# First stage's transfers respaced; GpSimd adds the last 512 keys' mask in attention, heads run batch by batch, that step's products join the next

### What does this kernel compute?

```python
x = layernorm(src) * (1.0 + scale) + shift
q, k, v = (heads(x @ W + b) for W, b in ((Wq, bq), (Wk, bk), (Wv, bv)))
scores = einsum('bhqd,bhkd->bhqk', q / sqrt(32), k) + attention_bias
scores = where(src_mask, -inf, scores)
ctx = einsum('bhqk,bhkd->bhqd', softmax(scores), v)
```

### Which lines change?

The mask of the last 512 keys is written out in the first stage as 0 or -1e30 in bfloat16 and added to the bias by GpSimd, five tiles ahead, so that TensorE has no mask product in a tile's fourth step. The value products of that step are issued in the next step, ahead of that step's own. Heads run batch by batch, and one mask buffer is reloaded between the batches, group by group. In the first stage v is stored in one piece per partition, and the mask's transfers and the store of the modulated rows are issued at other places in a chunk. A semaphore is shared by the stages.

```diff
 # first stage, SyncE
-            store_rows(0)
             for n in range(N):
                 b, c = divmod(n, NC)
+                store_rows(n)
                 if n + 2 < N:
                     load_x(n + 2)
-                wait_apart(sp, mask_turned, (n + 1) * NS, sp_gate)
-                sp.dma_start(mask8_tiles[n], mask8[:, :, :].bitcast(BF16)).then_inc(mask_stored, 16)
-                if n + 1 < N:
-                    sp.dma_start(mask_in[:, :, :], mask_tiles[n + 1]).then_inc(mask_loaded, 16)
                 for j in range(2 * KD):
...
-                    if j == 1 and n + 1 < N:
-                        store_rows(n + 1)
+                    if j == 2:
+                        wait_apart(sp, mask_turned, (n + 1) * (2 * NS), sp_gate)
+                        sp.dma_start(mask8_tiles[n], mask8[:, :, :].bitcast(BF16)).then_inc(mask_stored, 16)
+                        sp.dma_start(mask_add_tiles[n], mask_add[:, :, :]).then_inc(mask_stored, 16)
+                        if n + 1 < N:
+                            sp.dma_start(mask_in[:, :, :], mask_tiles[n + 1]).then_inc(mask_loaded, 16)
 # first stage, VectorE
-                dve.tensor_copy(mask8[:, part, :], mask_in[:, part, :], saturate=False).then_inc(mask_turned, 1)
+                dve.tensor_copy(mask8[:, part, :], mask_in[:, part, 0:S - BANK], saturate=False).then_inc(mask_turned, 1)
+                dve.tensor_scalar(mask_add[:, part, :], mask_in[:, part, S - BANK:S], MASKED, None, ALU.mult
+                                  ).then_inc(mask_turned, 1)
 # first stage, ScalarE's queue
-                        act.dma_start(v_tiles[n], v_out.rearrange("p h s t v -> p h (s t v)")).then_inc(v_stored, 16)
+                        act.dma_start(v_tiles[n], v_out.rearrange("p h s t v -> p (h s t v)")).then_inc(v_stored, 16)
 # attention, GpSimd
+            def add_mask(t):
+
+                q, b, w = t % NQ, t // (H * NQ), t % RING
+                if t == 0:
+                    pool.wait_ge(first_mask, 32)
+                if t // NQ % H == 0 and (q % U == 0 and t or t == 1):
+                    pool.wait_ge(group_mask[q // U], 32 * (b + 1))
+                pool.wait_ge(bias_loaded[w], (t // RING + 1) * 16)
+                pool.tensor_tensor(scores[w][:, LAST:S], scores[w][:, LAST:S], mask_add[:, q, :], ALU.add
+                                   ).then_inc(masked, 1)
+
+            for t in range(MASK_AHEAD):
+                add_mask(t)
+            for t in range(TILES):
+                if t + MASK_AHEAD < TILES:
+                    add_mask(t + MASK_AHEAD)
+                for c in range(1, NCK):
+                    pool.wait_ge(copied, t * NCK + c + 1)
+                    pool.tensor_tensor(low[t % 2][:, c, :], probs[t % 2][:, c, :], top[t % 2][:, c, :], ALU.subtract
+                                       ).then_inc(pool_low, 1)
 # attention, VectorE
+                if c == NCK - 1:
+                    dve.wait_ge(masked, t + 1)
                 wait_apart(dve, qk_done, t * NCK + c + 1, dve_gate)
 # attention, TensorE
                 if scoring:
                     s_out, q_in, k_in, m_in = scores_ahead(h, i)
-                    pe.matmul(s_out[:, :], q_in, k_in, start=True, stop=False)
+                    score = pe.matmul(s_out[:, :], q_in, k_in, start=True, stop=m_in is None)
+                    if m_in is None:
+                        score.then_inc(qk_done, 1)
                 for out, source in blocks[1:]:
                     last_turn = pe.transpose(out, source, ident[:, :])
                 if turning:
                     last_turn.then_inc(transposed, 1)
-                if adding:
+                place = (i + SB) % NCK
+                if adding and place == 0:
+                    contexts(h, i - 1)
+                if adding and place < NCK - 1:
                     contexts(h, i)
-                if scoring:
+                if scoring and m_in is not None:
                     pe.matmul(s_out[:, :], mask_diag[:, :], m_in, start=False, stop=True).then_inc(qk_done, 1)
 # attention, SyncE: order of the heads, and the mask between the batches
+                    if batch_ends and q % U == U - 1:
+                        wait_apart(sp, masked, hd * NQ + q + 1, sp_gate)
+                        load_mask(sp, b + 1, q + 1 - U, q + 1, group_mask[q // U])
...
-            head(0, 0, True, False)
-            head(0, 1, False, False)
-            with sp.Fori(1, H - 1) as h:
-                for b in range(B):
-                    head(h, b, False, False)
-            head(H - 1, 0, False, False)
-            head(H - 1, 1, False, True)
+            for b in range(B):
+                head(b, 0, 0, first=b == 0)
+                head(b, 1, 1)
+                with sp.Fori(1, H // 2 - 1) as pair:
+                    for side in range(2):
+                        head(b, pair * 2 + side, side)
+                head(b, H - 2, 0)
+                head(b, H - 1, 1, last=b == B - 1, batch_ends=b < B - 1)
```

More of the change, by code:

```diff
@@ L100, in make_identity, with project_phase @@
                        pattern=[[-1, P]], channel_multiplier=1).then_inc(s_ident, 1)
-def project_phase(nc, S, B, io, xada_dram, ada_dram, q2_dram, k2_dram, v_dram, mask8_dram):
+def project_phase(nc, sp_gate, S, B, io, xada_dram, ada_dram, q2_dram, k2_dram, v_dram, mask8_dram, mask_add_dram):
     NC = S // CH
@@ L117, in project_phase @@
     k_tiles = k2_dram.rearrange("t (b g p) (c n) -> b g c p t n", b=B, p=P, n=CH)
-    v_tiles = v_dram.rearrange("n h p v -> n p h v")
+    v_tiles = v_dram.rearrange("n p h v -> n p (h v)")
     mask_tiles = io["mask"].rearrange("b one (c s p) k -> (b one c) p s k", s=NS, p=P)
     mask8_tiles = mask8_dram.rearrange("(n s p) k -> n p s k", s=NS, p=P)
+    mask_add_tiles = mask_add_dram.rearrange("(n s p) k -> n p s k", s=NS, p=P)
     with ExitStack() as ctx:
@@ L155, in project_phase @@
         mask_in = sb("a_mask_in", [P, NS, S], U8)
-        mask8 = sb("a_mask8", [P, NS, S], F8)
+        mask8 = sb("a_mask8", [P, NS, S - BANK], F8)
+        mask_add = sb("a_mask_add", [P, NS, BANK], BF16)
         with nc.sbuf_tensor("a_w_ada", [P, KD, 2 * D], F32) as w_ada:
@@ L178, in project_phase @@
         mask_loaded, mask_turned, mask_stored = sem("a_mask_loaded"), sem("a_mask_turned"), sem("a_mask_stored")
-        sp_gate, dve_gate = sem("a_sp_gate"), sem("a_dve_gate")
+        dve_gate = sem("a_dve_gate")
         N_NORM = 2 * NS + 2 + NS
@@ L234, in _ @@
             sp.wait_ge(v_stored, 16 * N)
-            sp.wait_ge(mask_stored, 16 * N)
+            sp.wait_ge(mask_stored, 32 * N)
         @block.gpsimd
@@ L357, in turn_mask @@
                     if n:
-                        wait_apart(dve, mask_stored, n * 16, dve_gate)
-                dve.tensor_copy(mask8[:, part, :], mask_in[:, part, :], saturate=False).then_inc(mask_turned, 1)
+                        wait_apart(dve, mask_stored, n * 32, dve_gate)
+                dve.tensor_copy(mask8[:, part, :], mask_in[:, part, 0:S - BANK], saturate=False).then_inc(mask_turned, 1)
+                dve.tensor_scalar(mask_add[:, part, :], mask_in[:, part, S - BANK:S], MASKED, None, ALU.mult
+                                  ).then_inc(mask_turned, 1)
             def split_values(n):
@@ L509 @@
 PV_LAG = 12
+MASK_AHEAD = 5
 Q_PARTS = (0, 0, 1, 1)
@@ L513, with attention_phase @@
 LIFT = 20 * math.log(2.0)
-def attention_phase(nc, S, B, io, q2_dram, k2_dram, v_dram, mask8_dram, ctx_dram):
+def attention_phase(nc, sp_gate, S, B, io, q2_dram, k2_dram, v_dram, mask8_dram, mask_add_dram, ctx_dram):
     assert B == 2
@@ L533, in attention_phase @@
     mask_rows = mask8_dram.rearrange("(b q p) k -> b p q k", b=B, p=P)
+    mask_add_rows = mask_add_dram.rearrange("(b q p) k -> b p q k", b=B, p=P)
+    LAST = (NCK - 1) * BANK
     q_rows = q2_dram.rearrange("t (n r) k -> n t r k", r=HD)
     k_rows = k2_dram.rearrange("t (n r) k -> n t r k", r=HD)
-    v_rows = v_dram.rearrange("(b c) h p v -> b h p c v", b=B)
+    v_rows = v_dram.rearrange("(b c) p h v -> b h p c v", b=B)
     with ExitStack() as ctx:
@@ L544, in attention_phase @@
         mask_diag = sb("b_mask_diag", [P, P], BF16)
-        mask = [sb(f"b_mask{b}", [P, NQ, S], F8) for b in range(B)]
+        mask = sb("b_mask", [P, NQ, LAST], F8)
+        mask_add = sb("b_mask_add", [P, NQ, BANK], BF16)
         qst = [sb(f"b_qst{i}", [P, S], F32R) for i in range(2)]
@@ L563, in attention_phase @@
         zeroed, ident_ready = sem("b_zeroed"), sem("b_ident_ready")
-        first_mask, group_mask = sem("b_first_mask"), sem("b_group_mask")
-        mask_loaded = [sem(f"b_mask_loaded{b}") for b in range(B)]
+        first_mask = sem("b_first_mask")
+        group_mask = [sem(f"b_group_mask{g}") for g in range(NG)]
+        masked = sem("b_masked")
         head_loaded = [sem(f"b_head_loaded{i}") for i in range(2)]
@@ L573, in attention_phase, with load_head @@
```

(84 more changed lines are left out.)

### Where does the old version spend its time?

One profiled execution on the slowest core, in us unless ns is written; L12 is line 12 of the kernel. 1 busy time (PEld: TensorE's weight loads), 2 busy tenths in 40 slices (PEclk: granted clock), 3 DMA queues, 4 the chain that ended last, 5 costly groups with the idle time before them and its releaser, 6 DMA issues. The chain is left out here.

```text
span 4726.0 us, 101565 instructions
## 1 busy us (share of the span) xinstructions
PE 4423.5 (94%) x34769; PEld 3246.3 (69%) x34769; DVE 2728.0 (58%) x7217; ACT 2687.0 (57%) x3823; POOL 2063.5 (44%) x1876
## 2 busy tenths in 40 slices
PE   7886999999999999999999998899999996999998
PEld 6665888888888888888888886555555553444443
DVE  4553777777777777777777775322221123644443
ACT  3444888888888888888888886211111110221221
POOL 6562666666666666666666665100000001221220
PEclk9898999999999999999999998999999998999999
DMA  6678776778777777777777775211101003000000
GB/s 215 223 227 275 273 265 241 264 244 262 246 261 243 265 243 262 245 260 246 262 247 260 254 255 177 55 27 27 27 18 27 18 9 138 18 27 18 27 18 18
DMA packets 273773, 789.77 MB, mean 167 GB/s; under 512 B 85568, under 2 KB 135248, under 8 KB 199120
## 3 DMA queue, kind: packets, MB, share of 16 engines
q1 hardware_dynamic: 256976, 772.35, 49.1%
q10 hardware_dynamic: 16512, 12.98, 1.0%
HBM read 696.77 MB, written 88.48 MB: 166 GB/s over the span
## 5 line engine op out<-in xcount | busy, mean ns | idle before, releaser
L644 POOL TENSOR_TENSOR b_low<-b_probs 128x512 f16<-128x512 f32 x1536 | 1583.9, 1042 | 933.8 <-ACT b_probs L726 922.1
L653 DVE CUSTOM_DVE_ANT_0 b_scores<-b_s_bank,b_scores 128x512 f32<-128x512 f32 x2048 | 1410.2, 689 | 585.2 <-PE b_s_bank L816 512.9
L726 ACT ACTIVATE b_probs<-b_t_bank 128x512 f32<-128x512 f32 x2048 | 1215.3, 594 | 317.4 <-PE b_t_bank L810 317.4
L719 ACT ACTIVATE b_scores<-b_scores,b_shift 128x1024 f32<-128x1024 f32 x1024 | 1169.2, 1142 | 19.1 <-DVE b_lifted L658 19.1
L808 PE MATMUL b_s_bank<-b_kst,b_qst 128*128 128x512 f32 x2046 | 988.4, 483 | 23.5 <-DMA b_mask<-mask 12.8
L810 PE MATMUL b_t_bank<-b_ident,b_scores 128*128 128x128 f32 x6144 | 1003.3, 272 | 0.0
L810 PEld LDWEIGHTS b_t_bank<-b_ident,b_scores 128*128 128x128 f32 x6144 | 797.7, 140 | 143.9 <-issue 0.5
L796 PE MATMUL b_o_bank<-b_vh,b_probs 128*128 128x99 bf16 x8192 | 890.6, 208 | 1.3 <-POOL b_low L644 1.3
L797 PE MATMUL b_o_bank<-b_vh,b_low 128*128 128x66 bf16 x8192 | 862.5, 193 | 0.0
L816 PE MATMUL b_s_bank<-b_mask,b_mask_diag 128*128 128x512 fp8e4 x2046 | 779.2, 381 | 0.0
L796 PEld LDWEIGHTS b_o_bank<-b_vh,b_probs 128*128 128x128 bf16 x8192 | 712.0, 97 | 1.7 <-POOL b_low L644 1.7
(11 more groups left out here) (202 smaller groups left out, 4152.5 us busy)
## 6 DMA issues: line engine op xcount, KB each, us to landing
b_scores<-in_fside SPq DMA_DIRECT2D x512, 1024.0 KB, 5.2
b_qst<-q SPq DMA_DIRECT2D x128, 256.0 KB, 8.3
b_kst<-k SPq DMA_DIRECT2D x128, 256.0 KB, 9.0
q<-a_parts SPq DMA_DIRECT2D x32, 512.0 KB, 9.3
k<-a_parts SPq DMA_DIRECT2D x32, 512.0 KB, 4.6
v<-a_v_out ACTq DMA_DIRECT2D x8, 1584.0 KB, 9.1
b_vh<-v SPq DMA_DIRECT2D x32, 396.0 KB, 12.5
a_x_in<-in_x SPq DMA_DIRECT2D x8, 1024.0 KB, 5.4
```

The lines of the kernel that those rows point to most:

```text
L644: pool.tensor_tensor(low[par][:, c, :], probs[par][:, c, :], top[par][:, c, :], ALU.subtract).then_inc(pool_low, 1)
L653: dve.tensor_tensor_reduce(scores[w][:, cols], s_bank[c % SB][:, :], scores[w][:, cols], -1.0, 3.0e38, ALU.add, ALU.min, chunk_min[w % 2][ ...
L719: act.activation(scores[w][:, cols], scores[w][:, cols], ACT.Exp, bias=shift[w][:, 0:1], scale=-1.0).then_inc(exp_done, 1)
L726: act.activation(probs[w % 2][:, c, :], t_bank[c][:, :], ACT.Copy).then_inc(copied, 1)
```

### How fast was the old version?

| | |
|---|---|
| time, median of 3 runs | 4725.26 us (4724.74 to 4727.68) |
| the profiled execution's own time | 4727.81 us |
| its span | 4726.0 us |
| PE busy | 4423.5 us, 94% of the span |
| DVE busy | 2728.0 us, 58% |
| ACT busy | 2687.0 us, 57% |
| POOL busy | 2063.5 us, 44% |
| PE busy from 600 to 1500 us (attention) | 896.60 of 900 us, granted clock 1.00 |
| PE busy from 1500 to 2500 us (attention) | 996.16 of 1000 us, granted clock 1.00 |
| ACT busy in the same 1000 us | 878.48 us |
| POOL busy in the same 1000 us | 638.39 us |
| POOL's subtraction, 128x512, L644 | 1042 ns mean, 1536 of them |
| DMA engines' busy share from 1500 to 2500 us | 0.76 |
| PE busy from 120 to 240 us (first stage) | 103.01 of 120 us, granted clock 0.90 |

### What was expected?

TensorE was taken to set attention's pace, with its score product waiting for VectorE's bank. Sum: 4725 + 108 (longer tiles) - 25 (closing work) - 15 (first stage), about 4793 us; forecast 4790 us, range 4640 to 4835.

### Did it help?

The edit cost 1.5% of the run time.

The changed kernel takes 4796.07 us (median of 4 runs, 4795.24 to 4798.72), the kernel before 4726.47 us in the same comparison: 1.0149 times as long, 95% interval 1.0133 to 1.0165, so slower by 70 us. The profiled execution has a span of 4793.4 us (before 4726.0).

A forecast was written before the change was run, and what follows sets the result against it.

The forecast's parts named there:

- TensorE's step begins with a product that needs a bank which VectorE is still reading: Attention, step after the fourth: score product can't start before 1503.07, previously 1503.16; of 0.51 us taken out, 0.09 us is gained.
- A plain tile (one without VectorE's closing work) gets 0.21 us longer: Attention: 0.30 us of value products lie behind the wait, making a tile 0.21 us longer, 108 us in all.
- VectorE's closing work, the scaling of four finished tiles, shows less: Attention, each fourth tile: this work held TensorE already and now shows less; 25 us taken off as an estimate.
- GpSimd has room for one more addition of about 1 us a tile: Attention: one more GpSimd addition of about 1 us per tile fits in a tile of about 4.8 us.
- The first stage gives about 15 us: First stage: fewer, longer v pieces and later mask traffic give back part of ScalarE's 59.6 us wait, about 15 us.
- The start of attention stays as it is: Start of attention: the new transfers leave it unchanged; no gain counted there.
- If TensorE didn't wait, the mask products would give 108 us, 4602 us in all: Attention: bank free sooner or transposes run on; 108 us and first stage's 15 come off; faster by over 0.2%: 0.27.

### Why was the prediction right?

Attention handles a tile of 128 queries in four steps of 512 keys. In each step TensorE runs four transposes, a score product, value products and a mask product, which closes the score bank (a piece of TensorE's accumulation memory); VectorE then reads the bank. There are two such banks, so a score product waits until VectorE is done with the one that was filled two steps before. The change takes the mask product out of the fourth step and moves that step's value products into the next one.

The main cause of the measured slowdown: the moved value products stand behind a score product that waits for VectorE, and lengthen the loop between the two engines by 0.30 us in a plain tile, 0.23 us in the mean of eight tiles. Putting them back into their own step, with all else of the change kept, took the kernel from 4796.1 to 4682.8 us; leaving them in the next step but ahead of the waiting score product gave 4683.6 us; and moving them alone in the kernel before took it from 4724.9 to 4810.8 us.

The points of the prediction, whose sum was 4793 us and whose forecast 4790 us:

- *TensorE's step begins with a product that needs a bank which VectorE is still reading, and that product can start only 0.09 us earlier than before.* Right. Before, it started 1.43 us after the third mask product (1501.73 to 1503.16), after the change 1.34 us (1501.19 to 1502.53), and 1.32 to 1.34 us in the plain tiles of every kernel that was tried, wherever the value products stood. The Trainium skill, PSUM — Partial Sum Buffer, section Engine vs sequencer instructions, says that matmuls start and complete in program order; the trace agrees: while the score product waited 0.43 us, none of the three transposes and sixteen value products behind it had started.
- *A plain tile (one without VectorE's closing work) gets 0.21 us longer, 108 us over 512 tiles.* Right. Measured 4.76 to 4.99 us, 0.23 us or 118 us; the 0.02 us beyond are small shifts (two sets of value products take 0.61 us, one takes 0.30, and from a score product that had to wait to the next transpose it is 0.34 us, otherwise 0.32).
- *In each fourth tile VectorE's closing work, the scaling of four finished tiles, shows less, 25 us as an estimate.* Right in kind. The size had no working behind it, so that it came near is luck. Eight tiles took 38.76 us before (1512.45 to 1551.21), 0.68 us more than eight plain ones at 4.76; after, 40.14 us (1512.37 to 1552.51), 0.22 us more than eight at 4.99. The 0.46 us times 64 are 29 us. The fourth chunk is ready earlier now, so VectorE does it straight behind the closing work.
- *GpSimd has room for one more addition of about 1 us a tile.* Right: the addition takes 1165 ns, GpSimd is busy 835.71 us of the 1000 from 1500 to 2500 us, and with the mask added for one key in place of 512 (191 ns) the kernel took 4794.7 us.
- *The first stage gives about 15 us.* Near: its last product started 13.2 us earlier (387.4 to 374.2 us). This size was a guess too. The store of v took 5.2 us from issue to landing instead of 9.1, in 1,152 packets instead of 16,512 over the whole kernel for the same 12.98 MB, and from 100 to 470 us ScalarE waited 44.3 us for stores of q and k where it had waited 59.6. How much of the 13.2 us is due to v and how much to the order of the other transfers was not tried.
- *The start of attention stays as it is.* Not quite: from the first stage's last product to attention's first one it took 25.7 us before and 22.0 after, 3.7 us less. Together with the first stage that is 16.9 us.
- *If TensorE didn't wait, the mask products would give 108 us, 4602 us in all.* This was the other outcome the prediction named. No kernel came near. Even with the value products in their own step the time is 4683 us. The span of that kernel is 45.9 us shorter than before: attention's first score product comes 14.7 us earlier (398.4 instead of 413.1 us), from there to the last value products it takes 27.0 us less, and 4.2 us lie behind that. The wait for VectorE takes the rest of the 108 us: the score product after the fourth step is still held until 1.34 us after the third mask product (0.12 us after it would have been due), and in tiles with closing work VectorE holds further ones (one of them starts 0.24 us after its transpose, where 0.03 us is usual).

The sum by rows: 4726 + 118 for plain tiles - 29 for closing ones - 17 up to attention's first product is 4798 us, against 4796.1 measured.

### What carries over to other kernels?

When an engine runs in program order, work has a side of the next wait: ahead of it, it is free up to the length of the wait, behind it, it lengthens the loop between the two engines. With 0.30 us of value products a tile the kernel took 4683.6 us where they stood ahead of the wait and 4796.1 us where they stood behind it. The rest of the change was worth taking, for without the move it ran in 4682.8 us against 4724.9 before. Before taking work out of a step, find which handover ends the step behind it; here 0.51 us taken out of a step bought 0.09 us, since the bank came free no earlier. A busy share of 99.6%, TensorE's before the change from 1500 to 2500 us, does not say that an engine sets the pace alone: the slack to VectorE's handover was only 0.09 us, and it can be read off the starts of the instructions on both sides.

### What did the runs show of the hardware?

GpSimd's elementwise time differed at equal size: 128x512 took 1041 ns in the mean (1029 to 1057) subtracting a strided bfloat16 view from float into half and 1165 ns (1147 to 1182) adding bfloat16 to float into float, side by side in attention. Adding float to float in the feed-forward (L1032) took 1391 ns in the mean, but 1261 to 1727 ns one by one. Whether types, strides or the operation make the difference was not tried. In plain tiles VectorE started 0.57 us after the start of the mask product that closes a bank, or 0.59 to 0.60 us where its other work came first. A score product that waited for VectorE started 0.05 to 0.06 us after the end of the closing read; in the kernel before, where TensorE came later, it was 0.14 us (1503.02 to 1503.16). The store of v kept its bytes and changed its pieces. The Trainium skill, DMA: Bandwidth & Descriptors, section Why small descriptors are slow (HBM only), tells of a fixed overhead for each packet, and the trace agrees in direction, 9.1 to 5.2 us for the same bytes in a fourteenth of the packets. These packets took 0.6% of the 16 DMA engines' time over the span, before 1.0%. Other transfers beside it had moved too, so how much the packets alone make is not shown.
